# GpSimd makes its constant tables after, not before, its first subtraction

### Which function is being tuned?

```python
def _L0_cond_ref(x, weight, adapter_ids):
    w = weight[adapter_ids]
    return jnp.einsum('bsi,boi->bso', x, w)
...
x = x + _L0_attn_ref(_L0_cond_ref(x, L0_cond_weight, itok_B_3_7), L0_attn_Wq, L0_attn_Wk, L0_attn_Wv, L0_attn_Wo, L0_attn_cos, L0_attn_sin)
x = x + _L0_ffn_ref(_L0_cond2_ref(x, itok_B_0_2, L0_cond2_W, L0_cond2_lora_A, L0_cond2_lora_B_w), L0_ffn_W_base, L0_ffn_b_base, L0_ffn_W_router, L0_ffn_A, L0_ffn_B)
return x
```

### What was edited?

Split_xt(0) stands ahead of tables() in GpSimd's queue.

One line moves. All instructions, operands and waits stay the same.

```diff
@@ -435,8 +435,8 @@
                 pool.tensor_tensor(out_sb[:, 0:LEFT], right_raw[:, HALF:D], x1_bias[:, 0:LEFT], ALU.add
                                    ).then_inc(out_ready, 1)
 
+            split_xt(0)
             tables()
-            split_xt(0)
             split_condition(1, 0)
             split_condition(1, 1)
             split_xt(1)
```

### What does the profiler show before the change?

One profiled execution on the slowest core, in us unless ns is written; L12 is line 12 of the kernel. 1 busy time (PEld: TensorE's weight loads), 2 busy tenths in 40 slices (PEclk: granted clock), 3 DMA queues, 4 the chain that ended last, 5 costly groups with the idle time before them and its releaser, 6 DMA issues.

```text
span 220.5 us, 4767 instructions
## 1 busy us (share of the span) xinstructions
PE 206.6 (94%) x1701; PEld 162.0 (74%) x1701; DVE 169.5 (77%) x476; ACT 111.3 (50%) x255; POOL 93.3 (42%) x106
## 2 busy tenths in 40 slices
PE   6898989999899999999999999999999999799994
PEld 6787978786478767866877688768777866567684
DVE  1699465874988697969876987698769989997862
ACT  3797544569563528336655564555551633321210
POOL 6100950952979002953983349342950080002020
PEclk9999999999999999999999999999999999999999
DMA  5999966006004600235034401100200030002011
GB/s 114 371 396 361 367 207 217 3 12 226 3 0 93 221 0 4 49 110 178 13 98 87 166 1 52 46 12 0 98 0 3 1 107 15 1 0 98 0 49 51
DMA packets 18412, 21.12 MB, mean 96 GB/s; under 512 B 5844, under 2 KB 9940, under 8 KB 18388
## 3 DMA queue, kind: packets, MB, share of 16 engines
q1 hardware_dynamic: 18388, 20.81, 29.2%
HBM read 18.71 MB, written 2.10 MB: 94 GB/s over the span
## 4 chain that ended last, share of the span: by engine, by line
PE 72%; DVE 9%; SPq 5%; DMA 5%; ACT 4%; issue 3%; POOL 1%; DVEq 0%; ACTq 0%
PE bank L1352 13%; PE bank L1357 11%; PE bank L1353 11%; DMA xt_raw<-x_t 5%; PE bank L1447 4%; PE bank L1463 4%; PE bank L1423 3%; PE bank L1465 3%; PE bank L1464 3%; PE bank L1363 3%; PE bank L1377 3%; PE bank L1388 2%; DVE max_both L906 2%; PE bank L1548 2%; ACT late L526 2%
## 5 line engine op out<-in xcount | busy, mean ns | idle before, releaser
L413 POOL TENSOR_TENSOR rope_b<-rope_a,rope_b 128x512 f32<-128x512 f32 (+1 forms) x16 | 14.1, 898 | 38.2 <-DVE rope_b L1001 38.2
L394 POOL TENSOR_TENSOR cond_w_lo<-stage_d,cond_w_hi 128x512 fp32r<-128x512 f32 x16 | 20.7, 1304 | 20.4 <-ACT cond_w_hi L526 20.4
L906 DVE TRANSPOSE_TENSOR_REDUCE max_both<-bank 128x16 f32<-128x512 f32 x32 | 20.0, 683 | 4.6 <-PE bank L1397 4.4
L1352 PE MATMUL bank<-qkv_w_hi,c_t_hi 128*128 128x512 f32 (+1 forms) x64 | 21.2, 349 | 1.3 <-DVE c_t_lo L833 1.3
L1352 PE MATMUL bank<-fused_w_hi,late 128*128 128x324 f32 (+2 forms) x68 | 21.0, 321 | 1.4 <-ACT late L526 1.4
L394 POOL TENSOR_TENSOR cond_w_lo<-cond_raw,cond_w_hi 128x512 fp32r<-128x512 f32 x12 | 15.2, 1285 | 13.4 <-ACT cond_w_hi L526 13.4
L1353 PE MATMUL bank<-qkv_w_lo,c_t_hi 128*128 128x512 f32 (+1 forms) x64 | 20.4, 336 | 0.0
L1353 PE MATMUL bank<-fused_w_lo,late 128*128 128x324 f32 (+2 forms) x68 | 19.9, 306 | 0.0
L649 ACT ACTIVATE stage_a<-bank 128x512 f32<-128x512 f32 x32 | 16.5, 604 | 6.4 <-PE bank L1423 6.3
L422 POOL TENSOR_TENSOR x_bias<-x,bias_row 128x512 f32<-128x512 f32 x8 | 10.3, 1291 | 18.1 <-DVE out_sb L1122 17.8
L1352 PEld LDWEIGHTS bank<-fused_w_hi,late 128*128 128x128 f32 x68 | 12.8, 188 | 3.6 <-issue 3.2
(11 more groups left out here) (172 smaller groups left out, 596.6 us busy)
## 6 DMA issues: line engine op xcount, KB each, us to landing
stage_d<-cond_w_t SPq DMA_DIRECT2D x4, 1024.0 KB, 5.9
cond_raw<-cond_w_t SPq DMA_DIRECT2D x3, 1024.0 KB, 6.1
xt_raw<-x_t SPq DMA_DIRECT2D x8, 256.0 KB, 6.2
x_nat<-x SPq DMA_DIRECT2D x8, 256.0 KB, 2.7
out<-out_sb SPq DMA_DIRECT2D x8, 256.0 KB, 2.1
stage_a<-w_qkv SPq DMA_DIRECT2D x4, 384.0 KB, 7.3
stage_d<-ffn_t SPq DMA_DIRECT2D x4, 324.0 KB, 4.4
cond_raw<-cond_w_t SPq DMA_DIRECT2D x4, 256.0 KB, 4.9
```

The costliest lines, as they stand in the source:

```text
L394: pool.tensor_tensor(cond_w.lo[:, k, :], cond_raw[g % 2][:, k, :], f32(cond_w.hi[:, k, :]), ALU.subtract).then_inc(cond_lo, 1)
L413: pool.tensor_tensor(qk[:, at:at + w], rope_a[:, at:at + w], rope_b[:, at:at + w], ALU.add).then_inc(qk_ready, 1)
L906: nc.vector.tensor_reduce(max_both[:, j, :, :].rearrange("p a b -> p (a b)"), s_ps[j][:, :].rearrange("p (b s) -> p b s", s=TILE), AX_X, A ...
L1352: nc.tensor.matmul(out, lhs.hi[:, k, :], rhs.hi[:, k, cols], start=(k == 0), stop=False)
```

### How fast was the old version?

| | |
|---|---|
| median of 3 | 222.41 us (222.24 to 222.53) |
| the profiled execution's own time | 222.24 us |
| its span | 220.5 us |
| TensorE matmul busy | 206.6 us (94%) |
| VectorE busy | 169.5 us (77%) |
| ScalarE busy | 111.3 us (50%) |
| GpSimd busy | 93.3 us (42%) |
| granted TensorE clock | 1.00 of full speed |

### What did the forecast say?

The prediction took first loads and in-order weight preparation to bound the start, and TensorE, 94% busy, from about 12 us on. A 9.3 us shift less 2.0 us absorbed gave 222.4 + 7.3 = 229.7 us, range 228.0 to 231.2.

### Did it help?

Run time went up by 3.5%.

The changed kernel takes 230.38 us (229.81 to 230.53, 4 runs) against 222.43 us (222.24 to 222.53, 4 runs) for the kernel before: ratio 1.0354, 95% interval 1.0334 to 1.0373. The profiled execution takes 229.64 us with a span of 227.9 us, 7.40 us more than before in both.

What follows compares the result with a forecast made beforehand.

Steps and rivals of the forecast that it cites:

- the identity ready near 12.4 us: GpSimd at the start: the xt_lo subtraction ends at 11.25 us, then 1.19 us of making the identity.
- the warm-up of 5.68 us and the two fusions of 3.5 us in series: TensorE's queue at the start: condition matmuls of batch 0 start near 21.7 us instead of 12.40, a shift of 9.3 us.
- 2.0 us given back and 7.3 us left at the end: TensorE after the shift of 9.3 us: shrinking waits absorb 2.0 us; the remaining 7.3 us reaches the end.
- the wait for VectorE's low part of a fusion: TensorE's wait of 0.87 us for fused_w_lo, counted as given back because vector and scalar work is less late against TensorE.
- small waits: Further small waits, 0.2 to 0.4 us together, counted in the 2.0 us taken off the shift.
- One term of the give-back: Ahead of the first q and k transposes: ScalarE's 0.93 us xt_raw wait goes, and most of TensorE's 0.94 us.
- The other side: Later rounds: transfers that don't move set TensorE's waits and swallow the shift, 222.3 us; faster 0.01, within 0.2% 0.02.

### Why was the prediction right in sign and size?

**The main cause.** The kernel became 3.5% slower because TensorE's warm-up waits for the identity. TensorE's first instructions are warm-up matmuls on the identity whose result nobody reads, and they stand in front of all real work. With GpSimd's first subtraction put ahead of the identity, the identity waits for ScalarE's high part of x (GpSimd idle for 9.81 us), so the warm-up starts at 12.90 instead of 1.93 us. Two runs show it. With the changed order kept and the warm-up reading another tile the kernel took 222.79 us against 222.78 us for the kernel before, so this wait is the whole cost. And with the old order kept and the warm-up made to wait for that same subtraction it took 228.97 us, 2.87% more, at a warm-up start of 11.43 us. The late mask and other tables cost nothing that shows: with the identity alone put back in front the kernel took 223.01 us.

**The forecast had the identity ready near 12.4 us.** It was ready at 12.24 + 0.61 = 12.85 us. The subtraction started at 10.26 us instead of 9.95 us, as ScalarE was held a little by a load, and the select that makes the identity took 0.61 us where it had taken 0.29 us.

**It had the warm-up of 5.68 us and the two fusions of 3.5 us in series, so that condition(0) starts near 21.7 us.** The step is right, and condition(0) started at 21.84 us, but two errors nearly cancel, which is luck. The warm-up began at 12.90 us, 0.5 us after the forecast. From there to the first fusion it was 5.32 us instead of 5.68 us: in the kernel before too it was 7.37 - 1.93 = 5.44 us, as 5.68 us holds the end of the last matmul, which overlaps the fusion. From the first fusion to condition(0) it was 3.62 us; the forecast's terms add up to 12.4 + 5.68 + 3.5 = 21.6 us. Before, the fusions had been paced by VectorE's low parts of ffn_w, so that the warm-up hid in the wait for loads:

```profile
8.35 0.42 PE L1630 MATMUL bank<-shared,lora_bw_hi 128*128 128x324 f32 x1 [0.29 <-DVE shared L833]
...
10.09 0.42 PE L1630 MATMUL bank<-shared,lora_bw_hi 128*128 128x324 f32 x1 [0.18 <-DVE shared L833]
```

With the warm-up removed from the changed kernel the time was 222.18 us against 222.55 us: both the wait and the warm-up's own length vanish from the path.

**It had 2.0 us given back and 7.3 us left at the end.** The profiled execution kept 7.40 us of 9.44 us, so 2.04 us were given back. In the traces taken the amount is a fixed one: where the warm-up was made to wait for less, with delays of 4.51 and 7.80 us at condition(0), the spans grew by 2.3 and 5.6 us, 2.2 us less each. Most of it, 9.44 - 7.81 = 1.63 us, went between condition(0) and the first projection; in the changed kernel TensorE was busy for 8.64 of 8.64 us there, and for 9.40 of 10.27 us before. Of this, 8.84 - 7.81 = 1.03 us went at the wait for VectorE's low part of a fusion, forecast at 0.87 us and gone in the changed kernel:

```profile
28.61 0.41 PE L1630 MATMUL bank<-shared,late 128*128 128x324 f32 x1
```

The other 0.60 us went ahead of it, in delays of some 0.05 to 0.15 us each at the matmuls of fusion 2 and the transposes of the condition result. The forecast had taken off 0.2 to 0.4 us for small waits. The transposes of q and k gave 7.81 - 7.27 = 0.54 us, where most of 0.94 us had been counted, and 0.13 us was lost again behind them. So the sum of 2.0 us is met closer than its terms are.

**One term of the give-back was taken for more than it is.** The prediction counted most of TensorE's wait of 0.94 us ahead of the q and k transposes as a return on the delay, as ScalarE would no longer wait 0.93 us for the load of xt_raw. ScalarE's wait did go, and TensorE's fell to 0.40 us. But the same 0.40 us, with no wait of ScalarE for xt_raw, also stands in the traces of the runs whose TensorE was on time (the identity alone in front, the warm-up on another tile, no warm-up at all). The load landed late in the profiled execution of the kernel before, and that half microsecond is most likely a trait of this execution; no second trace of that kernel was taken. A link was missed as well: through ScalarE the late load put VectorE's 128x8 sign change of rope_sin at 25.28 us, where it took 1.08 us and ended at 26.36 us, as GpSimd's subtraction ended at 26.34 us; TensorE's product for the rotation had been ready since 25.59 us. In the changed kernel the sign change took 0.16 us and VectorE then waited 2.23 us for that product.

**The median.** 229.7 us was forecast and 230.38 us measured; the medians differ by 7.95 us, the profiled executions by 7.40 us, and their spans by 7.4 us. The difference of some 0.5 us lies outside the span: in the profiled execution of the changed kernel time and span are 1.74 us apart, in its four other ones 2.5 to 2.6 us, while the spans are the same or shorter (227.2 to 228.0 us). What is done in that time no run shows.

**The other side**, that later waits are set by transfers that do not move and swallow the shift, did not come about: behind 47.3 us of the changed kernel the stages have the lengths that they had behind 40 us before. TensorE was busy for 39.53 of 40 us in each of two such stretches, in both kernels.

### What carries over to other kernels?

Before an instruction is moved to the front of an in-order queue, look at what it waits for and at who waits for what stands behind it: 1.2 us of table making that no one seemed to need early held TensorE for 11 us. A warm-up belongs on data that is there at once, such as a tile that its own neighbour sets, and is worth keeping only if a run without it is slower; here one without it was not. When an engine that later is full starts late, subtract the waits that it had up to then (here 2.0 to 2.2 us for delays of 4.5 to 9.4 us) and expect the rest in full at the end.

### What did the runs show of the hardware?

**GpSimd and VectorE hold each other up, instruction by instruction.** The 128x8 sign change of rope_sin shows it best. GpSimd and VectorE in the kernel before:

```profile
25.04 1.30 POOL L389 TENSOR_TENSOR xt_lo<-xt_raw,xt_hi 128x512 fp32r<-128x512 f32 x1
...
25.28 1.08 DVE L877 TENSOR_SCALAR rope_sin<-rope_sin 128x8 f32<-128x8 f32 x1
```

and in the kernel whose warm-up read another tile, VectorE's line from its timeline and GpSimd's:

```profile
24.07 0.86 DVE L880 TENSOR_SCALAR rope_sin<-rope_sin 128x8 f32<-128x8 f32 x1
```

```profile
22.34 2.57 POOL L395 TENSOR_TENSOR cond_w_lo<-stage_d,cond_w_hi 128x512 fp32r<-128x512 f32 x2 [5.96 <-ACT cond_w_hi L527]
```

In the kernel before it ended at 26.36 us and GpSimd's subtraction at 26.34 us; in the other kernel at 24.93 us and GpSimd's pair of subtractions at 24.91 us. In the changed kernel it took 0.16 us: it started at 31.05 us, and GpSimd's subtraction beside it, 1.87 us long from 29.32 us, ended at 31.19 us. The Trainium skill, page "SBUF — State Buffer", section "SBUF: two separate sides", says that the two engines share one pair of ports as an exclusive lock. It holds between a GpSimd instruction and a VectorE instruction in a two-port mode or, where the GpSimd one reads SBUF, with two inputs in SBUF: whichever starts first keeps the pair for the whole instruction, and the other blocks. The three ends agree with it. GpSimd's four mask selects, 2.08 us early on, took 2.60 us in the changed kernel and 3.31 us with the identity alone in front, where VectorE subtracted cond_w beside them.

**TensorE starts slow, and for how long differs.** From the first warm-up matmul to the first fusion, the 16 warm-up matmuls (32 in the trace) took 5.15 us (with the warm-up waiting for xt_lo), 5.32 (changed kernel), 5.44 (kernel before), 5.91 (identity alone in front), 6.28 (warm-up on another tile) and 6.33 us (waiting for ffn_lo). Without a warm-up, fusion matmuls of one form started 0.27 us apart near 8.6 us and 0.15 us apart from 10.6 us on, after TensorE had been idle until 7.23 us. The granted clock reads 1.00, the level of 2.4 GHz, in all these stretches, so the slow part shows only in the matmuls: 0.47 us long near 8.6 us and 0.31 us from 10.6 us on. The Trainium skill, page "TensorE: Matmul & The Clock Gate", section "Part 1: The HAM clock gate (the "warmup" mystery)", says that an idle TensorE is held at 1.2 GHz until activity releases it and that the point at which it rises differs from run to run; the spacing, 1.8 to 1, is near the 2 to 1 of the two levels, and the six lengths fit. Each length is of one execution of a different kernel, so no run here shows how much of the difference is the kernel's own.
